# Four attention layers on one core: the first layer one turn ahead, and unread bf16 matmuls in TensorE's order

### What does this kernel compute?

```python
# L0: cross attention, 16 heads of 64, mask0, then layer norm (v_0)
q = x @ Wq + bq;  k = ctx @ Wk + bk;  v = ctx @ Wv + bv
y = norm(x + softmax(q k^T / 8 masked) v @ Wo + bo)
# L1: cross attention, heads of 16 with shared 16x16 weights, mask1,
#     norm, feed-forward 256 -> 1024 -> 256 with relu, norm
# L2: cross attention, heads of 16, norm
# L3: self attention (mask3), norm, cross attention, norm, feed-forward, norm
```

### What was edited?

The first layer (L0A, L0B up to its output projection) of turn i+1 now stands in the order of turn i. The program has three parts: `FIRST` (first layer of turn 0 alone), a loop of 15 turns `BODY` (first layer of the next turn, and later layers of this one), and `LAST` (later layers of turn 15 alone). The first layer gets tiles of its own (`q0`, `k0`, `v0`, `context0`, `c0_t`, `x0_t`, `y_n`), one set for both streams. To make room, both feed-forward blocks share one pair of weight tiles `wf`, `wg`, reloaded twice a turn (2 MB each time) by the steps `W6` and `W1`. x, the context and the result are laid out transposed in HBM, so `CT`, `XT` and the transposes of `OUT` are gone; an addition of a mask flag on VectorE takes the place of the last. `v16` is packed at 17 columns per head, its column of ones is written once. The order holds 52 steps `W` per loop turn (digit 8), none in `FIRST` or `LAST`.

```diff
-USES = {"CT": 1, "XT": 1, "K0": 2, ... "F2": 1, "OUT": 1}
+USES = {"K0": 2, ... "F2": 1, "W": 0}
+WARM = "8"
...
 def first_layer(s):
-    main = [("CT", s, L0A, 0), ("XT", s, L0A, 0), ("PEN", s, L0A, 0)]
+    main = [("LD", s, L0A, 0), ("PEN0", s, L0A, 0)]
...
-    return main, after
+    return main, after + [("O", s, L0B, 0)]
...
+def threads():
+    first = [first_layer(s) for s in range(STREAMS)]
+    later = [later_layers(s) for s in range(STREAMS)]
+    ahead = [sum((f[k] for f in first), []) for k in range(2)]
+    return ahead, [later[k % STREAMS][k // STREAMS] for k in range(3 * STREAMS)]
+AHEAD, LATER = threads()
+THREADS = LATER + AHEAD
...
 ORDER = (
+    "8404888588800815888481554800186800880088080888160116006202121202012212012220107222211240133303401313"
...
+BODY = Segment(THREADS, ORDER)
+FIRST = Segment(AHEAD, FIRST_ORDER)
+LAST = Segment([t[:-1] if t[-1][0] == "W1" else t for t in LATER], LAST_ORDER)
...
+                    elif st.kind in ("W6", "W1"):
+                        for x in two:
+                            wait_used(sp, w, w.seg.last_use["F2", x, a, 0])
+                            settle(sp)
+                        to_f, to_g = ("w5f", "w5g") if st.kind == "W6" else ("w1f", "w1g")
+                        sp.dma_start(wf[:, :, :], t[to_f]).then_inc(ff_dma.sem, 16)
+                        sp.dma_start(wg[:, :, :], t[to_g]).then_inc(ff_dma.sem, 16)
...
+                    if kind == "W":
+                        wait_misc_free(pe, w, u)
+                        for _ in range(2):
+                            mm(flat(b), ident_b[:, :], pen3[:, :, :], start=True, stop=True)
                         continue
...
-                    if kind == "CT":
-                        pe.wait_ge(load_ctx[s].sem, load_ctx[s].at(i, 16))
-                        ins = turn_square(b, rows[s])
-                    elif kind == "XT":
-                        pe.wait_ge(load_x[s].sem, load_x[s].at(i, 16))
-                        ins = turn_square(b, y_t[s])
...
-                    elif kind == "OUT":
-                        wait_made(i, u, "F2", s, 6)
-                        ins = turn_square(b, y_t[s])
...
+            steps(When(FIRST, 0, 0))
+            pe.wait_ge(primed, 2)
+            with pe.Fori(0, TURNS - 1) as i:
+                steps(When(BODY, i, 1))
+            pe.wait_ge(primed, 3)
+            steps(When(LAST, 0, TURNS))
```

More of the change, by code:

```diff
@@ L58, in first_layer @@
     after = []
-    for p, (a, n) in enumerate(pairs):
+    for a, n in pairs:
         if n == 0:
@@ L87, in prepare @@
     if a == L1:
-        out = [("O", s, a - 1, 0)] + norm(s, 0)
+        out = norm(s, 0)
     elif a == L2:
-        out = context_out + norm(s, 1) + feed(s, 1) + norm(s, 2)
+        out = context_out + norm(s, 1) + feed(s, 1)
+        out += [("W6", s, 1, 0)] if s == STREAMS - 1 else []
+        out += norm(s, 2)
     elif a == SA:
@@ L98, in prepare, with last_steps, later_layers @@
     return out
[L101 to L108, removed]
+def last_steps(s):
+    out = [("T", s, CA, 0), ("O", s, CA, 0)] + norm(s, 6) + feed(s, 6) + [("OUT", s, CA, 0)]
+    return out + ([("W1", s, 6, 0)] if s == STREAMS - 1 else [])
+def later_layers(s):
+    main, after, keys = [], [], [("LDR", s, L1, 0), ("PEN1", s, L1, 0)]
     for a in (L1, L2, SA, CA):
@@ L129, in schedule @@
[L129 to L141, removed]
@@ L144 @@
[L144 to L153, removed]
@@ L154 @@
[L154 to L164, removed]
+    return main + last_steps(s), after, keys
+def threads():
[3 more added lines that the diff above has]
+    return ahead, [later[k % STREAMS][k // STREAMS] for k in range(3 * STREAMS)]
@@ new lines, with __init__ @@
+class Segment:
+    def __init__(self, lists, order):
+        left = [list(t) for t in lists]
+        assert [order.count(str(k)) for k in range(len(left))] == [len(t) for t in left]
+        raw = [left[int(k)].pop(0) if k != WARM else ("W", 0, 0, 0) for k in order]
+        steps, u, e, z, g, l = [], 0, 0, 0, 0, 0
+        for kind, s, a, n in raw:
+            steps.append(Step(kind, s, a, n, u, e, z, g, l))
+            u += USES.get(kind, 0)
+            e += kind in ("E", "S0", "X")
+            z += kind == "S0"
+            g += kind == "PV0" or (kind == "PV" and n % 2 == 0)
+            l += kind == "LNa"
+        assert all(t.u < u for t in steps if t.kind == "W")
+        self.steps = steps
+        self.uses, self.n_units, self.turned, self.groups, self.norms = u, e, z, g, l
+        self.units = [t for t in steps if t.kind in ("E", "S0", "X")]
+        self.unit_no = {(t.s, t.a, t.n): t.e for t in self.units if t.kind != "X"}
+        self.last_top = {(t.s, t.a): t.e for t in self.units if t.kind == "X"}
+        self.by_keys = [[t.e for t in self.units if t.kind == "E" and t.e % 2 == w] for w in range(2)]
+        self.turned_no = {(t.s, t.a, t.n): t.z for t in steps if t.kind == "S0"}
+        self.group_no = {(t.s, t.a, t.n if t.kind == "PV0" else t.n // 2): t.g for t in steps
+                         if t.kind == "PV0" or (t.kind == "PV" and t.n % 2 == 0)}
+        self.summed_no = {(t.s, t.a, t.n): no for no, t in enumerate(t for t in steps if t.kind == "C")}
+        self.last_use = {(t.kind, t.s, t.a, t.n): t.u + USES[t.kind] - 1 for t in steps if t.kind in USES}
+        self.pen0_no = {t.s: no for no, t in enumerate(t for t in steps if t.kind == "PEN0")}
+        self.k0_no = {}
+        self.kq_no = {}
+        for t in steps:
+            if t.kind in ("K0", "Q0"):
+                self.k0_no[t.kind, t.s, t.a] = 2 * len(self.k0_no)
+            if t.kind in ("K", "Q"):
+                self.kq_no[t.kind, t.s, t.a] = sum(1 for _, s, _ in self.kq_no if s == t.s)
@@ L165 @@
+BODY = Segment(THREADS, ORDER)
+FIRST = Segment(AHEAD, FIRST_ORDER)
+LAST = Segment([t[:-1] if t[-1][0] == "W1" else t for t in LATER], LAST_ORDER)
+assert BODY.n_units % 2 == 0 and BODY.turned % 2 == 0
+When = namedtuple("When", "seg i turn")
 K_DMAS = {L1: 8, L2: 6, SA: 6, CA: 6}
@@ L207, in build, with __init__, at, pair @@
             every = []
-            def __init__(self, name, per_turn):
+            def __init__(self, name, of):
                 self.sem = ctx.enter_context(nc.semaphore(name))
-                self.per_turn = per_turn
+                self.per_turn, self.in_first = of(BODY), of(FIRST)
                 Signal.every.append(self)
-            def at(self, turn, n):
+            def at(self, w, n):
                 assert n + self.per_turn > 0, n
-                return turn * self.per_turn + (self.per_turn + n)
+                return w.i * self.per_turn + ((w.turn + 1) * self.per_turn + n)
         Signal.every = []
-        def pair(name, per_turn):
-            return [Signal(f"{name}_{i}", per_turn) for i in range(2)]
+        def pair(name, of):
+            return [Signal(f"{name}_{i}", of) for i in range(2)]
+        def each(name, of):
+            return [Signal(f"{name}_{s}", lambda seg, s=s: of(seg, s)) for s in range(STREAMS)]
+        def count(seg, s, *kinds):
+            return sum(1 for t in seg.steps if t.kind in kinds and t.s == s)
+        def dmas(seg, s, kind, each_pass):
+            return 16 * sum(each_pass[a] for k, s_, a in seg.kq_no if (k, s_) == (kind, s))
         w0q, w0k, w0v = (sb(n, [P, KT, 1024]) for n in ("w0q", "w0k", "w0v"))
@@ L241, in build @@
         ident_b = sb("ident_b", [P, P], BF16)
[L242 to L246, removed]
+        small = sb("small", [P, 32])
+        half = small[:, 0:2]
         pen3 = sb("pen3", [P, QT, S], BF16)
         pen3_t = sb("pen3_t", [P, QT, S], BF16)
-        flag = sb("flag", [P, 4 * QT])
+        flag_row = sb("flag_row", [P, S])
         two = range(STREAMS)
+        q0, k0 = (sb(n, [P, PAIRS, S], F32R) for n in ("q0", "k0"))
+        v0 = sb("v0", [P, QT, H0, 64])
+        context0 = sb("context0", [P, FT, S])
+        c0_t = sb("c0_t", [P, KT, S])
+        x0_t = [sb(f"x0_t{s}", [P, KT, S]) for s in two]
+        mask0 = sb("mask0", [P, QT, S], mybir.dt.uint8)
+        pen0 = sb("pen0", [P, QT, S], BF16)
+        y_n = [sb(f"y_n{s}", [P, KT, S]) for s in two]
         q_st = [sb(f"q_st{s}", [P, PAIRS, S], F32R) for s in two]
-        k_st = [sb(f"k_st{s}", [P, PAIRS, S], F32R) for s in two]
         k_wide = [sb(f"k_wide{s}", [P, PAIRS, S], F32R) for s in two]
         inner = [sb(f"inner{s}", [P, FT, S]) for s in two]
-        v_aug = [sb(f"v_aug{s}", [P, QT * H * SLOT]) for s in two]
+        v16 = [sb(f"v16{s}", [P, QT, HEAD * H + SLOT - HEAD]) for s in two]
         rows = [sb(f"rows{s}", [P, QT, D]) for s in two]
@@ L293, in build @@
         summed = [sb(f"summed{c}", [P, S]) for c in two]
-        recip = [sb(f"recip{c}", [P, 2 * 4]) for c in two]
+        recip = [small[:, 16 + 8 * c:24 + 8 * c] for c in two]
+        ones_b = probs[0][:, 0, 0, 0:P // 2].bitcast(BF16)
         wide = [ps(f"wide{w}", [P, QT, 2, S]) for w in two]
@@ L313, in build @@
[L313 to L331, removed]
```

(143 more changed lines are left out.)

602 lines of the change are left out of this document (311 added, 291 removed).

### Where does the old version spend its time?

One profiled execution on the slowest core, in us unless ns is written; L12 is line 12 of the kernel. 1 busy time (PEld: TensorE's weight loads), 2 busy tenths in 40 slices (PEclk: granted clock), 3 DMA queues, 4 the chain that ended last, 5 costly groups with the idle time before them and its releaser, 6 DMA issues.

```text
span 7699.8 us, 111556 instructions
## 1 busy us (share of the span) xinstructions
PE 6402.8 (83%) x40388; PEld 4257.3 (55%) x40580; DVE 3466.2 (45%) x7273; ACT 3039.3 (39%) x6608; POOL 215.9 (3%) x491
## 2 busy tenths in 40 slices
PE   6888788888888888888888888888888888888888
PEld 4556465554655546555465554555555555555555
DVE  4434444344444444444444444544445444454443
ACT  3344443434434344343443433434334343343433
POOL 0000000000000000000000000000000000000000
PEclk9899898998989989898898989899898998989989
DMA  2311312122121221222212212122121211213112
GB/s 83 39 31 26 39 24 37 31 30 35 26 35 31 30 34 27 35 33 28 34 27 34 35 26 34 27 35 35 26 34 27 38 31 26 36 26 43 26 26 37
DMA packets 276991, 254.05 MB, mean 33 GB/s; under 512 B 41841, under 2 KB 275122, under 8 KB 276402
## 3 DMA queue, kind: packets, MB, share of 16 engines
q1 hardware_dynamic: 276402, 246.22, 22.1%
HBM read 31.12 MB, written 8.39 MB: 5 GB/s over the span
## 4 chain that ended last, share of the span: by engine, by line
PE 61%; DVE 12%; DMA 8%; issue 7%; ACT 6%; SPq 5%; POOL 2%; ACTq 0%; POOLq 0%; DVEq 0%
PE misc L562 24%; PE acc L588 7%; DMA q_st<-inner 5%; PE wide L653 4%; PE misc L570 4%; DVE neg_max L987 4%; SPq L488 4%; PE wide L676 3%; PE misc L700 3%; PE wide L608 3%; PE acc L624 3%; PE misc L724 2%; DVE probs L1013 2%; PE misc L760 2%; ACT probs L817 2%
## 5 line engine op out<-in xcount | busy, mean ns | idle before, releaser
L987 DVE TENSOR_REDUCE neg_max<-wide 128x4 f32<-128x1024 f32 x1024 | 1211.6, 1221 | 642.4 <-PE wide L676 641.2
L817 ACT ACTIVATE probs<-wide 128x1024 f32<-128x1024 f32 x768 | 775.5, 1025 | 774.1 <-PE wide L653 593.2
L676 PE MATMUL wide<-k_wide,q_st 63*128 63x256 f32 x4096 | 618.0, 401 | 312.8 <-DMA q_st<-inner 169.6
L676 PEld LDWEIGHTS wide<-k_wide,q_st 63*128 63x128 f32 x4096 | 397.6, 246 | 678.8 <-DVE neg_max L987 215.8
L588 PE MATMUL acc<-probs,v_aug 128*32 128x256 f32 x8192 | 691.1, 437 | 19.2 <-ACT probs L817 11.7
L653 PE MATMUL wide<-q_st,k_wide 64*128 64x256 f32 x4096 | 540.0, 358 | 42.1 <-DVE neg_max L987 31.8
L653 PEld LDWEIGHTS wide<-q_st,k_wide 64*128 64x128 f32 x4096 | 351.0, 216 | 352.1 <-issue 238.6
L570 PE MATMUL misc<-ident,rows 128*128 128x128 f32 x1536 | 264.8, 299 | 300.9 <-DVE rows L1047 174.2
L826 ACT ACTIVATE probs<-wide,top 128x256 f32<-128x256 f32 x1024 | 470.6, 478 | 46.9 <-DVE top L1003 46.9
L902 ACT ACTIVATE x_t<-misc,cols 128x256 f32<-128x256 f32 x384 | 196.5, 565 | 637.6 <-PE misc L570 637.2
L1003 DVE TENSOR_REDUCE top<-wide 128x2 f32<-128x512 f32 x512 | 329.2, 685 | 230.2 <-PE wide L608 229.9
(11 more groups left out here) (117 smaller groups left out, 10250.4 us busy)
## 6 DMA issues: line engine op xcount, KB each, us to landing
k_wide<-inner SPq DMA_DIRECT2D x768, 128.0 KB
q_st<-inner SPq DMA_DIRECT2D x768, 128.0 KB
rows<-in_ctx SPq DMA_DIRECT2D x32, 256.0 KB, 3.2
y_t<-in_x SPq DMA_DIRECT2D x32, 256.0 KB, 3.6
out<-rows SPq DMA_DIRECT2D x32, 256.0 KB, 2.2
q_st<-neg_max_rows SPq DMA_DIRECT2D x256, 16.0 KB
mask<-in_mask SPq DMA_DIRECT2D x33, 64.0 KB
k_wide<-few_rows SPq DMA_DIRECT2D x68, 8.0 KB
```

The costliest lines, as they stand in the source:

```text
L676: ins = mm(wide[w][:, j, qt, :], q_st[s][rr, n, qt * P:qt * P + P], k_wide[s][rr, n, :], start=a != SA and qt == 0, stop=True, skip_group_ ...
L817: ins = fn(probs[w][:, :, :, :], wide[w][:, :, :, :], ACT.Exp, scale=SCALE[a])
L987: v.tensor_reduce(neg_max[s][:, :, PAIRS + n::H].rearrange("p t j -> p j t"), wide[w][:, :, :, :], AX_X, ALU.max, negate=True).then_inc(wi ...
```

### How long did it take before?

| | before |
|---|---|
| median time | 7696.01 us |
| the profiled execution, its time and its span | 7701.55 us, 7699.8 us |
| TensorE matmuls busy | 6402.8 us (83%), 40388 matmuls |
| VectorE, ScalarE busy | 3466.2 us (45%), 3039.3 us (39%) |
| mean granted clock of TensorE | 0.901 |
| chain that ended last: TensorE, VectorE, DMA | 61%, 12%, 8% |
| issue of the first and of the last turn's context loads | 44.2 us, 7223.4 us |
| first matmul of a later layer's scores (L676) | 184.4 us |

### Faster or slower?

Faster: a run takes 8.9% less time than it did.

The kernel after takes 7013.58 us, the median of four executions (7004.05 to 7018.23), against 7698.11 us for the kernel before on the same chip. The ratio is 0.9107, with a 95% interval from 0.9092 to 0.9123. The profiled execution has a span of 7002.2 us.

The account below looks back on a forecast made before the run. TensorE was taken as the bound. Fifteen turns of 428 us (480 - 7 - 30 + 15 - 30) are 6420 us; with 130 in front, 365 at the end and 45 setup, 6960 us, range 6700 to 7260.

Parts of the forecast that it names:

- What bounds the kernel: In a 480 us turn: TensorE bounds, with 400 us of matmuls, 80 us of waits, a fifth at 1.2 GHz.
- A turn of 428 us: Loop turn: 480 us less 7 for transposes, 30 of idle time and 30 from the clock, plus 15 for unread matmuls.
- Which waits closed: TensorE's longest waits, for normalised rows, the q stack's transfer and the context load, were put at 27 us per turn together.
- The clock: Matmuls at the lower clock, 77 us per turn: a full clock would give back 38 us, 30 expected.
- Removed transposes: In each turn 24 transposes go, at 0.30 us each, saving 7 us.
- The ends: Outside the loop: first layer alone in front about 130 us, later layers alone at the end about 365, setup 45.
- The way to a slower kernel: Whole kernel: clock stays, as many waits created as filled, unread matmuls delay real ones; about 8250 us, chance of slower 0.06.

### Why was the prediction right?

The predicted time was 6960 us, and 7014 us were measured. The main cause of the gain is the mixing of the next turn's first layer into the later layers of this one. With the unread matmuls left out, the kernel still took 7138 us against 7698 us before, so 560 of the 685 us come without them. With the same steps put one behind the other instead of mixed, it took 8695 us: the order alone is worth 103 us per turn. The unread matmuls bring the last 125 us.

- **What bounds the kernel.** The prediction took TensorE as the bound, 400 us of matmuls and 80 us of waits in a turn of 480 us, with a fifth of the time at 1.2 GHz. That was right: closing waits and raising the clock is what made the turn shorter. In the kernel after, TensorE is busy for 389 us of a turn and idle for 38 us, and the granted clock in the loop is 0.98 instead of 0.90.
- **A turn of 428 us.** Measured were 427 us, from terms that erred and cancelled, which is in part luck. Mixing was to cut idle time by 30 us per turn; without the unread matmuls it fell from 78 to 56 us, by 22. The unread matmuls were to add 15 us net, 44 us at most less what falls into waits. They occupy 29 us and cut idle time by 18, so they add 11. The clock was to return 30 us. Real matmul time fell by 20 us without unread matmuls, 7 of which were booked for the transposes, and by up to 20 more with them, so up to 33. Matmul records that are missing from the traces leave some 5 us of uncertainty in each split between busy and idle.
- **Which waits closed.** The prediction named three long ones: for normalised rows, for the transfer of the q stack and for the context load. Only the last was closed by mixing, from 87.6 to 9.3 us in the whole kernel. The wait for rows went from 174 to 145 us by mixing and to 60 us with the unread matmuls. The one for the q stack went from 170 to 66 and 22 us, but that for the k stack at the same place rose from 9 to 84 and 116 us. The rest of what mixing brought are shorter waits, as of the score matmuls for the row maximum, from 122 to 62 us.
- **The clock.** The prediction gave both causes one number. The measurement splits them: the rewrite without unread matmuls lifts the clock from 0.90 to 0.93, and the unread matmuls lift it to 0.98. They shorten the real matmuls by 14 to 20 us per turn and fill 18 us of waits, and cost 23 to 29 us of busy time; the lower values count the overlap of their records with real ones to the real ones.
- **Removed transposes.** They were booked at 7 us per turn. The two loads' share, 16 of 24 transposes, was measured by itself in the old kernel: 7659 us instead of 7700 us, 3 us per turn, where 16 transposes at 0.30 us would be 5.
- **The ends: the term that failed.** The first layer alone in front was put at 130 us, from the 140 us that it and the preparation behind it took in the old kernel. It took 189 us, 59 more. TensorE was busy for 138 us of that, at a clock of 0.84, and idle for 51 us. In the old kernel those 140 us held 123 us of matmuls, at 0.98, and 17 us of idle time. The prediction took it for granted that the part would run as densely as before. But one set of tiles now serves both streams, so one stream follows the other, and nothing else is there to fill in. TensorE waits 29 us for VectorE's scaled probabilities in this part, where the old kernel's 140 us had 6 us of this wait. That the shared tiles are the reason is read from the code and this wait; no run with two sets shows it. The loop, the later layers alone (360 us instead of 365) and the setup (41 instead of 45) came out 8, 5 and 4 us below their terms, so the profiled execution had a span of 7002 us; it was the fastest of four, and their median is 7014 us.
- **The way to a slower kernel.** It needed the clock to stay and the unread matmuls to delay real ones. The clock rose in every run with unread matmuls, but the delay exists. With 52 unread steps put into the old order, ahead of its long waits, the clock rose from 0.90 to 0.93 and the kernel took 1.0045 times its old time. With four instead of two unread matmuls per step, the new kernel lost 137 us. It did not decide here, because mixing had gained first, and the steps of the new order cost less than they returned.

The clock's behaviour can be seen at one place of the turn. Four transposes behind a wait of 3.57 us take 1.11 us, at a granted clock of 0.50. In the kernel after, twelve unread matmuls fill that wait, and the same four take 0.60 us at a clock of 1.00. The Trainium skill, page TensorE: Matmul & The Clock Gate, section What's actually happening, says that the clock is gated by how busy TensorE has recently been and knows a half and a full rate; the traces agree, with a mean clock of 0.84 in the loop where TensorE was busy for 77% of the turn, 0.90 at 84%, 0.93 at 87%, and 0.98 at 91%.

### What carries over to other kernels?

Where one engine binds and still idles at serial places, give it independent work from the next turn before anything else; here that brought most of 560 us, the rest coming from transposes that went (41 us for two thirds of them in the old kernel). The clock rose with it, from 0.90 to 0.93, as there were fewer gaps. Filler matmuls come second. Their worth is what they fill and what clock they return, less what they delay, and neither a higher clock nor a higher busy share says which way that goes. The parts that a pipelined loop leaves in front and behind run unmixed and should be costed by their idle time: they took 549 us here for one turn's work that had taken 479.

### What did the runs show of the hardware?

A granted clock raised from 0.901 to between 0.926 and 0.933, in ten executions of the old order with unread matmuls, came with a median time longer by 0.45%. Two unread matmuls of 512 columns occupy less than their durations say: their median is 379 ns, but 1560 of them covered 437 us, 280 ns each. The wait for the k stack, 7.7 us in each turn, comes a little after the reload of the feed-forward weights, but the reload is not what holds it. In one turn the reload was issued at 3209 us and the DMA share was back at 0.00 from 3224 to 3228 us; the transfers of the k stack were issued from 3233.0 us on, behind those of a q stack, and while TensorE waited for them, to 3244.5 us, the DMA share (packet times over the span of the 16 engines) was 1.17 to 1.18 at 124 GB/s. About 0.5% of the matmul records of the kernel before are missing (40388 matmuls against 40580 weight loads), so its busy time is somewhat understated and its idle time overstated.
